# Convolving two chunks of the first tile on TensorE, with the dt projection first and the constants in two groups

## The chip, the cores and the metric

One Trainium2 chip, 8 cores. Each core computes one of the eight images by itself, with the same program. The metric is the device time in microseconds of the slowest core. The engines are TensorE (PE in the profile; its weight loads are PEld), VectorE (DVE), ScalarE (ACT), GpSimd (POOL) and SyncE (SP, which issues the transfers).

## What is computed

A group normalisation (32 groups; its helper is not part of the text below), a Mamba-2 block and a second stage of box sums. What matters here is the start of the block:

```python
zxbcdt = xf @ W_in                                   # x: 4096 tokens x 384 per image
z, xBC, dt = split(zxbcdt)                           # 768, 768 + 32, 12 columns
dt = softplus(dt + dt_bias)
xBC = silu(conv3x3_depthwise(xBC) + b_conv)          # 'SAME', on the 64 x 64 image
y = ssd(x_inner * dt, -exp(A_log) * dt, B, C)        # scan over all tokens, 12 heads
y = layernorm(y + x_inner * D) * silu(z)
out = y @ W_out
```

## The kernel before

An image is cut into eight tiles of 8 rows (512 tokens), a tile into four slots of 128 tokens. The 768 channels of x_inner are six chunks of 128 partitions; B and C are a seventh, small one ("bc"). The loop `walk_scan` runs the 32 slots. While the slots of tile t run, tile t+1 is projected and convolved in pieces between them. The first tile has no tile ahead of it, so its projection and its whole convolution stand in the setup, in front of the loop, with the normalisation, the split of the weights into a high and a low part, and dt for all tokens. Each engine runs its own list of instructions in the order written, with semaphores between the lists.

The setup goes like this. SyncE issues x, then the constants of the normalisation, then all other constants, which count on one semaphore, `consts_loaded` (L360). TensorE, ScalarE and GpSimd wait for all of them. VectorE takes statistics of x (L1169) and normalises it (L1176, six instructions). TensorE projects chunk 0 of tile 0 (`first_proj`, L515), then dt for all tokens in two groups of four tiles (`dt_project`, L604), which ScalarE copies out and TensorE turns (`dt_transpose`, L612). VectorE then computes softplus in 21 dependent steps (L1211 to L1230) with one Exp on ScalarE between the fourth and the fifth. ScalarE's operations all stand on L843, so they are told apart by tiles.

The depthwise convolution has nine taps per chunk. ScalarE stores a projected chunk into `conv_in` (`store_xbc`) and makes the first tap (`first_tap`). For chunks 0, 1, 4 and 5 VectorE adds the other eight (`conv`, L1130, one SCALAR_TENSOR_TENSOR each). For chunks 2 and 3 (`FIRST_POOL`) ScalarE makes each product into `x_dt` (`products`) and GpSimd adds it (L449). VectorE then does bc (`bc_conv`, L1146 and L1149), and ScalarE applies Silu to each chunk and to bc (`silu`). Slot 0 on TensorE begins with `move_c` (L554) and waits for all seven Silus; its transposes with C (L702) wait for ScalarE's copy `cz`, which stands behind ScalarE's table load for Exp. GpSimd also makes the first decay masks (`mask_decays`, L436), for which softplus must be through.

TensorE's three sums of decays (L638) have ScalarE's three exponentials behind them (`to_from`, `e_total`). Before the loop, ScalarE also stores chunks 0 and 1 of tile 1 with their halo rows and makes their first taps.

Of the kernel before, what the change touches and what calls it, by code (L numbers as in the profile page):

```python
# [63 lines left out]
FIRST_POOL = 2, 3  # L64
FIRST_STEPS = len(FIRST_POOL) * (TAPS - 1)

# [36 lines left out]
CONSTS = ["neg_a", "after", "w_xbc", "w_bc", "w_dt", "w_conv", "b_conv", "dt_bias", "ident", "upto", "ones",  # L103
          *(f"w_z{k}" for k in range(KC)), "d_chan", "head_mask", "c_sel", "pair_mask", "chan", "w_out"]
# [18 lines left out]
def build(nc, A):  # L123
    with ExitStack() as ctx:
# [81 lines left out]
        w_z = [y[:], x_dt[:, 0], x_dt[:, 1]]  # L206
# [46 lines left out]

        def l1_sums(i):

            return (ring_banks, y_sums)[i % 2]
# [5 lines left out]
        consts_loaded = sem("consts_loaded")  # L262
        setup_done = sem("setup_done")
# [77 lines left out]
        conv_first_tile_product = sem("conv_first_tile_product")  # L341

# [44 lines left out]
        def _(e):  # L387
# [39 lines left out]
            e.wait_ge(consts_loaded, 16 * len(CONSTS))  # L427
            e.tensor_tensor(d_diag[:], ident[:].unsqueeze(1).to_broadcast([P, ZC, P]),
# [12 lines left out]
            added = 0  # L441
            for n, c in enumerate(FIRST_POOL):
                acc = conv_out[:, 0, c]
                e.wait_ge(conv_first_tap, c + 1)
                for tap in range(1, TAPS):
                    e.wait_ge(conv_first_tile_product, n * (TAPS - 1) + tap)
                    if added:
                        e.wait_ge(conv_first_tile_added, added)
                    e.tensor_tensor(acc, acc, x_dt[:, tap % 2, 0:TT], ALU.add).then_inc(conv_first_tile_added, 1)  # L449
                    added += 1  # L450
                if n == 0:
                    e.wait_ge(softplus_step, SP_STEPS)
                    for j in range(2):
                        mask_decays(j)
# [38 lines left out]
        def _(e):  # L493
# [16 lines left out]
            def first_proj(c):  # L510

                if c > 1:
                    e.wait_ge(xbc_stored, START + (c - 1) * 2)
                for k in range(KC):
                    mm = e.matmul(proj[c % 2][:], w_xbc[:, k, c * P:(c + 1) * P], xb[:, k, W:W + TT],  # L515
                                  start=(k == 0), stop=(k == KC - 1))
                mm.then_inc(xbc_projected, 1)

            def in_proj(tile, c):
# [4 lines left out]
                e.wait_ge(xbc_stored, START + (tile * XC + c) * 2)  # L524
                parts = ((w_xbc_hi, x_hi), (w_xbc_hi, x_lo), (w_xbc_lo, x_hi))
                for n, (w, x) in enumerate(parts):
                    for k in range(KC):
                        mm = e.matmul(proj[0][:], w[:, k, c * P:(c + 1) * P], x[:, k], start=(n == 0 and k == 0),  # L528
# [3 lines left out]
            def bc_proj(tile):  # L532

                e.wait_ge(xbc_stored, START + (tile + 1) * XC * 2)
# [22 lines left out]
            def z_proj(t, h, q, outs, halves=(0, 1)):  # L557

                if 0 in halves:
# [54 lines left out]

            first_proj(0)
            e.wait_ge(x_normalised, NORMS)
            for n in range(DT_GROUPS):
                dt_project(n)
# [11 lines left out]
            for c in range(3, XC):  # L630
                first_proj(c)
            bc_proj(0)


            e.wait_ge(softplus_step, SP_STEPS - 2)
            e.wait_ge(row0_stored, 1)
            for mask, bank in ((upto[:], y_sums[:, 0]), (after, y_sums[:, 1]), (ones, ring[0])):
                e.matmul(bank[:, 0:NSUB * HEADS], mask, a_dt, start=True, stop=True).then_inc(a_summed, 1)  # L638
# [199 lines left out]
        def _(e):  # L838
# [6 lines left out]
            def store_xbc(t, c, halo):  # L845

                if halo:
                    e.wait_ge(conv_tap, (t - 1) * TPT + (c // 2 + 1) * TPP)
# [3 lines left out]
                act(conv_in[:, c, 2:ROWS + 2, 1:W + 1], proj[c % 2 if t == 0 else 0][:].rearrange("p (r w) -> p r w", w=W), ACT.Copy  # L852
# [585 lines left out]
```

## Time and profile before

| what | us |
| --- | --- |
| median of 3 runs (lowest 914.72, highest 996.83) | 915.1 |
| the profiled execution, its own time | 915.67 |
| its span, first to last instruction (slowest core, core 0) | 913.9 |
| spans of the other cores | 910.7 to 913.2 |
| busy: TensorE / VectorE / ScalarE / GpSimd | 812.8 / 735.5 / 557.4 / 387.8 |
| granted TensorE clock, mean over the cores | 0.961 to 0.965 |

The profiled execution's own time is 1.8 us more than its span; sums worked out from the trace are made against the own time and then set against the median. All times in rows are from the span's start. The shares of busy time are means over the whole span. The setup is its first eighth, and the engines take turns there, so the setup is read from the chain of waits and from the timelines.

### The profile page before, as it was taken

How to read it: one execution, taken by the hardware profiler on the slowest of the kernel's cores; microseconds unless marked ns; L12 is line 12 of the kernel's file. 1: busy time of each engine (PE TensorE's matmuls, PEld its weight loads, DVE VectorE, ACT ScalarE, POOL GpSimd, SP SyncE). 2: the span in 40 equal slices, each digit the busy share in tenths (PEclk: the TensorE clock that was granted, in tenths of full speed). 3: DMA queues.
4: the chain of work that ended last, by engine and by line, in shares of the span. 5: the costliest groups of instructions: out<-in, count | busy, mean ns of one | idle time of the engine just before them, and what ended most of it. 6: DMA issues, size and time to landing. Idle time of an engine off the chain costs nothing.

```text
span 913.9 us, 15114 instructions; the slowest of 8 cores (910.7 to 913.9 us)
## 1 busy us (share of the span) xinstructions
PE 812.8 (89%) x5690; PEld 698.5 (76%) x5690; DVE 735.5 (80%) x1128; ACT 557.4 (61%) x1080; POOL 387.8 (42%) x397
## 2 busy tenths in 40 slices
PE   0394398999999999999999999999999898699996
PEld 0242286888888888888888888888878787599995
DVE  4689889979889898989888898989895431378996
ACT  0145547685766776576766766675755553188885
POOL 2119226345444444444453455344534521046655
PEclk9997599999999999999999999999999998699998
DMA  8600000000000000000000000000000000001111
GB/s 264 209 1 0 1 1 1 1 19 1 18 1 19 1 19 18 2 18 2 18 1 18 1 19 17 3 19 1 18 1 19 18 1 23 16 35 66 57 53 70
DMA packets 17911, 24.42 MB, mean 27 GB/s; under 512 B 2832, under 2 KB 14128, under 8 KB 17584
## 3 DMA queue, kind: packets, MB, share of 16 engines
q1 hardware_dynamic: 17840, 23.46, 8.3%
q8 instruction: 46, 0.75, 0.4%
q14 instruction: 25, 0.20, 0.1%
HBM read 17.16 MB, written 6.29 MB: 26 GB/s over the span
## 4 chain that ended last, share of the span: by engine, by line
PE 63%; DVE 25%; issue 3%; SPq 3%; ACT 3%; DMA 1%; POOL 1%; DVEq 0%; POOLq 0%; ACTq 0%
DVE conv_out L1130 12%; PE proj L580 10%; PE proj L528 8%; PE proj L567 8%; PE y_sums L682 7%; PE turned L803 5%; PE y_sums L670 3%; PE y_sums L675 3%; PE ring L724 3%; PE ring L813 3%; DVE bc_acc L1149 3%; PE y_sums L813 2%; PE turned L589 2%; PE turned L697 2%; SPq L360 2%
## 5 line engine op out<-in xcount | busy, mean ns | idle before, releaser
L1130 DVE SCALAR_TENSOR_TENSOR conv_out<-conv_in,w_conv,conv_out 128x512 f32<-128x512 f32 x368 | 324.6, 945 | 0.0
L436 POOL TENSOR_SCALAR_AFFINE_SELECT a_tri<-a_hi 128x512 fp32r<-128x512 f32 x96 | 77.0, 802 | 180.0 <-PE ring L724 180.0
L418 POOL TENSOR_TENSOR gate<-gate,y_affine 128x768 f32<-128x768 f32 x32 | 79.3, 2477 | 120.4 <-ACT y_affine L843 120.4
L580 PE MATMUL proj<-gate,w_out 128*128 128x256 f32 x540 | 127.2, 386 | 0.0
L580 PEld LDWEIGHTS proj<-gate,w_out 128*128 128x128 f32 x540 | 101.4, 192 | 13.5
L682 PEld LDWEIGHTS y_sums<-x_dt,mix 128*128 128x128 f32 x768 | 97.7, 191 | 14.2 <-DVE mix L1293 5.8
L682 PE MATMUL y_sums<-x_dt,mix 128*128 128x64 f32 x768 | 96.5, 269 | 2.1 <-DVE mix L1293 2.1
L843 ACT ACT_TABLE_LOAD x66 | 84.7, 1283 | 2.5 <-PEq L1430 1.3
L1304 DVE TENSOR_TENSOR gained<-ring,pair_mask 96x256 f32<-96x256 f32 x32 | 13.4, 418 | 88.5 <-PE ring L762 88.5
L843 ACT ACTIVATE gate<-proj 128x512 f32<-128x512 f32 x48 | 28.4, 592 | 86.2 <-PE proj L567 86.2
L436 POOL TENSOR_SCALAR_AFFINE_SELECT a_tri<-a_lo 128x512 fp32r<-128x512 f32 x96 | 81.0, 843 | 0.0
L843 ACT ACTIVATE mix<-ring 128x512 f32<-128x512 f32 x96 | 53.7, 592 | 32.6 <-PE ring L724 32.6
L843 ACT ACTIVATE y_affine<-turned,chan 128x128 f32<-128x128 f32 x192 | 70.2, 462 | 1.0 <-PE turned L589 1.0
L1293 DVE TENSOR_TENSOR mix<-mix,bc_m 128x512 f32<-128x512 f32 x96 | 66.1, 740 | 5.1 <-ACT mix L843 5.0
L724 PE MATMUL ring<-a_tri,after_r 128*128 128x512 f32 x192 | 59.4, 419 | 8.4 <-ACT mix L843 5.5
L423 POOL TENSOR_TENSOR xz_lo<-xb,xz_hi 128x768 fp32r<-128x768 f32 x15 | 33.2, 2210 | 79.0 <-ACT xz_hi L843 79.0
L843 ACT ACTIVATE cs<-ring 96x256 f32<-96x256 f32 x32 | 12.2, 381 | 71.4 <-PE ring L732 71.4
L567 PE MATMUL proj<-xz_hi,w_z_hi 128*128 128x256 f32 x288 | 54.1, 296 | 0.0
L803 PE MATMUL turned<-xres,conv_out 128*128 128x128 f32 x384 | 50.2, 282 | 0.4 <-ACT conv_out L843 0.4
L843 ACT ACTIVATE conv_out<-proj 128x384 f32<-128x384 f32 x86 | 36.3, 493 | 22.1 <-PE proj L794 22.1
L567 PE MATMUL proj<-xz_hi,w_z_lo 128*128 128x256 f32 x288 | 49.7, 280 | 0.0
L567 PE MATMUL proj<-xz_lo,w_z_hi 128*128 128x256 f32 x288 | 49.6, 280 | 0.0
(172 smaller groups left out, 1810.5 us busy)
## 6 DMA issues: line engine op xcount, KB each, us to landing
xb<-in_x SPq DMA_DIRECT2D x8, 768.0 KB, 13.3
xres<-in_x SPq DMA_DIRECT2D x16, 384.0 KB, 4.0
out<-gate SPq DMA_DIRECT2D x32, 192.0 KB, 1.9
gate<-in_w_xbc SPq DMA_DIRECT2D x1, 1152.0 KB, 11.2
w_out<-in_w_out SPq DMA_DIRECT2D x1, 1152.0 KB, 10.6
x_dt<-in_w_z SPq DMA_DIRECT2D x2, 384.0 KB, 6.4
y<-in_w_z SPq DMA_DIRECT2D x1, 384.0 KB, 7.8
xres<-in_band_c SPq DMA_DIRECT2D x1, 220.5 KB, 2.7
```

Source lines behind the costliest of these rows:

```text
L418: e.tensor_tensor(v, v, y_affine[:], ALU.mult).then_inc(rows_gated, 1)
L436: e.affine_select(a_tri[:, n % 2, part].rearrange("p (h l) -> p h l", h=HG), a.unsqueeze(2).to_broadcast([P, HG, P]), pattern=[[0, HG], [1 ...
L528: mm = e.matmul(proj[0][:], w[:, k, c * P:(c + 1) * P], x[:, k], start=(n == 0 and k == 0), stop=(n == len(parts) - 1 and k == KC - 1))
L567: mm = e.matmul(proj[1][:, c * HALF:(c + 1) * HALF], w[:, k, (2 * q + c) * P:(2 * q + c + 1) * P], x[:, k], start=(n == 0 and k == 0), sto ...
L580: mm = e.matmul(proj[1][:, n * HALF:(n + 1) * HALF], w_out[:, k, m * P:(m + 1) * P], gate[:, h, k], start=(k == 0), stop=(k == ZC - 1))
L682: return e.matmul(y_sums[:, h // (HEADS // 2), at:at + HD], mix[:, h // HG, (h % HG) * P:(h % HG + 1) * P], x_dt[:, i % 2, h * HD:(h + 1) ...
L724: mm = e.matmul(ring[j % 2], after_r[:], a_tri[:, (s * NG + j) % 2, part], start=(part == 0), stop=(part == 1))
L803: mm = e.matmul(turned[:, n, k * P:(k + 1) * P], src[:, i % 2, k * P:(k + 1) * P], band, start=True, stop=True)
L813: mm = e.matmul(l1_sums(i)[:, n, BAND_LO[k]:BAND_HI[k]], src[:, i % 2, k * P:(k + 1) * P], band_c[:, k, 0:BAND_HI[k] - BAND_LO[k]], start= ...
L843: return e.activation(out, in_, func, **kw)
L1130: e.scalar_tensor_tensor(out=acc, in0=conv_in[:, c, dy:ROWS + dy, dx:dx + W], scalar=w_conv[:, c, tap:tap + 1], in1=acc, op0=ALU.mult, op1 ...
L1293: e.tensor_tensor(v, v, bc_m[:].unsqueeze(1).to_broadcast([P, HG, P]), ALU.mult).then_inc(mix_ready, 1)
```

## The change

- Two chunks of tile 0, 4 and 5 (`FIRST_PE`), are convolved on TensorE: ScalarE multiplies the identity with each of a chunk's nine tap weights, which gives nine 128x128 diagonals a chunk (`first_diag`, in the free half of `conv_out`), and TensorE sums nine matmuls of them with shifted views of `conv_in` into a bank of `turned`. ScalarE's Silu reads that bank. One chunk, 3, is left to ScalarE and GpSimd; chunks 0, 1 and 2 to VectorE, interleaved, and behind bc.
- dt group 0 is projected ahead of chunk 0 of x; x is normalised in two equal halves, and TensorE starts after the first.
- The constants load in two groups with a semaphore each. w_z, in one transfer, goes to `conv_out` in place of `y` and `x_dt`, and is split by one instruction per part.
- The bc projection moves ahead of chunks 4 and 5; the sums of decays between the two chunks' matmuls; chunk 1 of tile 1 gets the second bank of `proj`; its store and that of chunk 0 move behind all Silus.

```diff
-FIRST_POOL = 2, 3
+FIRST_DVE = 0, 1, 2
+FIRST_POOL = 3
+FIRST_PE = 4, 5
...
-CONSTS = ["neg_a", "after", "w_xbc", "w_bc", "w_dt", "w_conv", "b_conv", "dt_bias", "ident", "upto", "ones",
-          *(f"w_z{k}" for k in range(KC)), "d_chan", "head_mask", "c_sel", "pair_mask", "chan", "w_out"]
+CONSTS = ["w_dt", "neg_a", "dt_bias", "ident", "after", "w_xbc", "w_bc", "w_conv", "b_conv", "upto", "ones"]
+LATE_CONSTS = ["w_z", "d_chan", "head_mask", "c_sel", "pair_mask", "chan", "w_out"]
...
+            dt_project(0)
             first_proj(0)
             e.wait_ge(x_normalised, NORMS)
-            for n in range(DT_GROUPS):
-                dt_project(n)
+            dt_project(1)
...
-            for c in range(3, XC):
+            first_proj(3)
+            bc_proj(0)
+            for c in range(4, XC):
                 first_proj(c)
...
+            for n, c in enumerate(FIRST_PE):
+                e.wait_ge(first_diags_ready, n + 1)
+                e.wait_ge(xbc_stored, START + (c + 1) * 2)
+                if n == 1:
+                    e.wait_ge(softplus_step, SP_STEPS - 2)
+                    sum_decays()
+                for tap in range(TAPS):
+                    src = conv_in[:, c, tap // 3:ROWS + tap // 3, tap % 3:tap % 3 + W]
+                    mm = e.matmul(turned[:, n], first_diag[:, n, tap], src, start=(tap == 0), stop=(tap == TAPS - 1))
+                mm.then_inc(conv_first_tile_summed, 1)
+            e.wait_ge(late_consts_loaded, 16 * len(LATE_CONSTS))
...
+            e.wait_ge(dt_transposed, DT_GROUPS)
+            for n, c in enumerate(FIRST_PE):
+                for tap in range(TAPS):
+                    a = act(first_diag[:, n, tap], ident[:], ACT.Identity, scale=w_conv[:, c, tap:tap + 1])
+                a.then_inc(first_diags_ready, 1)
+                if n == 0:
+                    store_xbc(0, 1, False)
+                    e.wait_ge(softplus_step, SP_TO_EXP)
+                    act(sp0[:], sp2, ACT.Exp).then_inc(dt_exp, 1)
+            store_xbc(0, 2, False)
...
+            products(6, TAPS)
+            silu(0, 0, BC)
+            e.wait_ge(conv_first_tile_summed, 1)
+            silu(0, 0, FIRST_PE[0])
+            e.wait_ge(conv_first_tile_added, TAPS - 1)
+            silu(0, 0, FIRST_POOL)
+            e.wait_ge(conv_first_tile_summed, 2)
+            silu(0, 0, FIRST_PE[1])
+            e.wait_ge(conv_tap, TPT)
+            e.sem_inc(conv_first_tap, len(FIRST_PE))
+            for c in FIRST_DVE:
+                silu(0, 0, c)
             for c in range(2):
-                silu(0, 0, c)
-            e.wait_ge(conv_first_tile_added, FIRST_STEPS)
...
+                store_xbc(1, c, True)
+                first_tap(1, c)
...
-            for lo, hi in ((0, 2 * TT), (2 * TT, H * W)):
+            for lo, hi in ((0, H * W // 2), (H * W // 2, H * W)):
...
-            conv(0, 0, 0, 0, TPP)
-            conv(0, 0, 1, 0, TPP, 4)
             bc_conv(0)
+            conv_first_tile()
```

The order on TensorE in the setup, before: from the first projection to the sums of decays (`proj<-xb,gate` is a chunk's projection, `y_sums<-xb,w_dt` the dt projection).

```order
L515 MATMUL proj<-xb,gate 128x512 x3
L604 MATMUL y_sums<-xb,w_dt 32x512 x24
L612 MATMUL turned<-ident,conv_out 128x128 x8
L515 MATMUL proj<-xb,gate 128x512 x6
L627 MATMUL y_sums<-xb,gate 128x64 x18
L515 MATMUL proj<-xb,gate 128x512 x9
L540 MATMUL proj<-xb,w_bc 32x64
```

The same place after the change; `turned<-conv_in,conv_out` are the taps of a chunk by its diagonals.

```order
L619 MATMUL y_sums<-xb,w_dt 32x512 x12
L528 MATMUL proj<-xb,gate 128x512 x3
L619 MATMUL y_sums<-xb,w_dt 32x512 x12
L627 MATMUL turned<-ident,conv_out 128x128 x8
L528 MATMUL proj<-xb,gate 128x512 x6
...
L528 MATMUL proj<-xb,gate 128x512 x6
L665 MATMUL turned<-conv_in,conv_out 128x512 x9
L633 MATMUL y_sums<-y_affine,upto 128x384
...
L665 MATMUL turned<-conv_in,conv_out 128x512 x9
```

Half of dt moved ahead of the first chunk, and eighteen taps came in behind the last two chunks, with the sums of decays between them.

ScalarE's order around the Exp of softplus (`a_lo<-y`), before:

```order
L843 ACTIVATE conv_out<-y_sums 128x512 x2
L843 ACTIVATE a_lo<-y 128x384
L843 ACTIVATE conv_in<-proj 128x8x64 x2
L843 ACTIVATE conv_in<-y_sums 128x4x64
L843 ACTIVATE conv_in<-y_sums 128x2x64
L843 ACTIVATE conv_out<-conv_in,w_conv 128x512 x3
```

And after; `conv_out<-ident,w_conv` are the diagonals.

```order
L872 ACTIVATE conv_out<-y_sums 128x512
L872 ACTIVATE conv_out<-ident,w_conv 128x128 x9
L872 ACTIVATE conv_in<-proj 128x8x64
L872 ACTIVATE a_lo<-y 128x384
L872 ACTIVATE conv_out<-ident,w_conv 128x128 x9
L872 ACTIVATE conv_in<-proj 128x8x64
L872 ACTIVATE conv_in<-y_sums 128x4x64
```

Nine diagonals and one store now stand between the copy of dt and the Exp, nine more behind it.

ScalarE's order from the last Silus to the copy `cz` for which slot 0 waits, before:

```order
L843 ACTIVATE conv_out<-conv_out,b_conv 128x512 x4
L843 ACTIVATE conv_in<-conv_in 128x132
L843 ACTIVATE conv_in<-proj 128x8x64
L843 ACTIVATE conv_out<-conv_in,w_conv 128x512
L843 ACTIVATE conv_out<-conv_out,b_conv 128x512 x2
L843 ACTIVATE bc<-bc_acc,b_conv 128x128
L843 ACT_TABLE_LOAD
L843 ACTIVATE table_probe<-minus_half 128x1
L843 ACTIVATE cz<-ring 128x128
```

And after:

```order
L872 ACTIVATE conv_out<-conv_out,b_conv 128x512 x3
L872 ACTIVATE conv_in<-conv_in 128x132
L872 ACTIVATE conv_in<-proj 128x8x64
L872 ACTIVATE conv_out<-conv_in,w_conv 128x512
L872 ACTIVATE conv_in<-conv_in 128x132
L872 ACTIVATE conv_in<-proj 128x8x64
L872 ACTIVATE conv_out<-conv_in,w_conv 128x512
L872 ACT_TABLE_LOAD
L872 ACTIVATE table_probe<-minus_half 128x1
L872 ACTIVATE cz<-ring 128x128
```

The halo, store and first tap of tile 1's two chunks moved from between the Silus to behind the last one, ahead of `cz`.

## Rows read from the trace of the kernel before

**Rows 1.** The chain of waits: start us, us, what was on it.

```profile
31.01 10.57 DMA w_out<-in_w_out
41.62 5.32 PE proj L515 x6
46.94 5.33 PE y_sums L604 x48
69.56 36.85 DVE conv_out L1130 x32
109.74 0.41 ACT bc L843
112.88 0.59 PE turned L702 x2
...
154.14 2.30 PE proj L545 x24
```

**Rows 2.** VectorE's timeline: start, us, operation, count [idle before and its releaser].

```profile
34.31 7.63 DVE L1176 TENSOR_SCALAR xb<-xb,g_mean,g_rstd 128x1024 f32<-128x1024 f32 x6 [1.05 <-POOL g_rstd L402]
43.86 2.56 DVE L1182 TENSOR_TENSOR w_xbc_lo<-gate,w_xbc_hi 128x2304 fp32r<-128x2304 f32 x1 [1.78 <-ACT w_xbc_hi L843]
47.43 1.76 DVE L1094 TENSOR_TENSOR x_lo<-xb,x_hi 128x1536 fp32r<-128x1536 f32 x1 [0.93 <-ACT x_hi L843]
...
53.72 0.75 DVE L1211 TENSOR_TENSOR a_lo<-turned,dt_bias 128x192 f32<-128x192 f32 x2 [1.05 <-PE turned L612]
...
56.12 0.36 DVE L1218 TENSOR_SCALAR y<-a_lo 128x384 f32<-128x384 f32 x1 [0.66 <-ACT a_lo L843]
```

**Rows 3.** TensorE's timeline (a float32 matmul is two records).

```profile
53.44 5.32 PE L515 MATMUL proj<-xb,gate 128*128 128x512 f32 x12
58.59 4.13 PE L627 MATMUL y_sums<-xb,gate 128*128 128x64 f32 x36
```

**Rows 4.** L1130 alone in three stretches: length, busy, (instructions touched), granted clock, DMA.

```profile
79.52:83.64 4.12, 4.12 (x5) 0.85 0.00 0
83.67:97.05 13.38, 13.38 (x9) 0.65 0.01 2
97.08:106.30 9.22, 9.22 (x15) 0.69 0.00 0
```

**Rows 5.** ScalarE's timeline.

```profile
93.89 0.30 ACT L843 ACTIVATE conv_in<-conv_in 128x132 f32<-128x132 f32 x1
...
95.58 1.28 ACT L843 ACT_TABLE_LOAD   x1
96.88 2.56 ACT L843 ACTIVATE conv_out<-conv_out,b_conv 128x512 f32<-128x512 f32 x4
...
111.56 0.26 ACT L843 ACTIVATE cz<-ring 128x128 f32<-128x128 f32 x1
...
145.23 2.19 ACT L843 ACTIVATE y_affine<-turned,chan 128x128 f32<-128x128 f32 x6
```

**Rows 6.** GpSimd's timeline.

```profile
41.65 1.76 POOL L428 TENSOR_TENSOR d_diag<-ident,d_chan 128x768 f32<-128x768 f32 x1 [7.37 <-DMA w_out<-in_w_out]
66.05 12.98 POOL L449 TENSOR_TENSOR conv_out<-conv_out,x_dt 128x512 f32<-128x512 f32 x8 [22.64 <-ACT x_dt L843]
...
114.69 0.64 POOL L436 TENSOR_SCALAR_AFFINE_SELECT a_tri<-a_hi 128x512 fp32r<-128x512 f32 x1 [18.10 <-PE ring L724]
```

**Rows 7.** Windows: length, then PE, PEld, DVE, ACT, POOL busy; granted clock, DMA share, GB/s.

```profile
42.00:47.00 5.00, 5.00 (x10) 1.60 (x13) 2.72 (x3) 5.00 (x5) 1.40 (x1) 1.00 0.00 1
...
98.60:110.20 11.60, 0.01 (x2) 0.01 (x2) 11.29 (x22) 4.14 (x9) 0.00 (x0) 0.61 0.00 0
110.20:118.00 7.80, 7.80 (x29) 5.90 (x30) 4.98 (x8) 3.01 (x6) 3.31 (x4) 0.50 0.00 0
```

**Rows 8.** SyncE's timeline, and the DMA issues of 15 to 45 us (KB each, us to landing).

```profile
23.45 0.72 SPq L360 DMA_DIRECT2D mix<-in_ones  x1
...
mix<-in_ones SPq DMA_DIRECT2D x1, 64.0 KB, 7.6
```

More of the change, by code:

```diff
@@ L252, in build, with proj_of @@
         y_sums = ctx.enter_context(nc.psum_tensor("y_sums", [P, 2, 512], F32))
+        def proj_of(tile, c):
+            return proj[c % 2 if tile == 0 or (tile == 1 and c == 1) else 0]
         def l1_sums(i):
@@ L527, in in_proj @@
                     for k in range(KC):
-                        mm = e.matmul(proj[0][:], w[:, k, c * P:(c + 1) * P], x[:, k], start=(n == 0 and k == 0),
+                        mm = e.matmul(proj_of(tile, c)[:], w[:, k, c * P:(c + 1) * P], x[:, k], start=(n == 0 and k == 0),
                                       stop=(n == len(parts) - 1 and k == KC - 1))
@@ L532, in bc_proj @@
             def bc_proj(tile):
-                e.wait_ge(xbc_stored, START + (tile + 1) * XC * 2)
+                e.wait_ge(xbc_stored, START + ((tile + 1) * XC if tile else 3) * 2)
                 for k in range(KC):
@@ L613, in dt_transpose, with sum_decays @@
                 mm.then_inc(dt_transposed, 1)
+            def sum_decays():
+                for mask, bank in ((upto[:], y_sums[:, 0]), (after, y_sums[:, 1]), (ones, ring[0])):
+                    e.matmul(bank[:, 0:NSUB * HEADS], mask, a_dt, start=True, stop=True).then_inc(a_summed, 1)
+            dt_project(0)
             first_proj(0)
             e.wait_ge(x_normalised, NORMS)
-            for n in range(DT_GROUPS):
-                dt_project(n)
+            dt_project(1)
             for n in range(DT_GROUPS):
@@ L629, in _ @@
             mm.then_inc(row0_projected, 1)
-            for c in range(3, XC):
+            first_proj(3)
+            bc_proj(0)
+            for c in range(4, XC):
                 first_proj(c)
-            bc_proj(0)
-            e.wait_ge(softplus_step, SP_STEPS - 2)
             e.wait_ge(row0_stored, 1)
-            for mask, bank in ((upto[:], y_sums[:, 0]), (after, y_sums[:, 1]), (ones, ring[0])):
-                e.matmul(bank[:, 0:NSUB * HEADS], mask, a_dt, start=True, stop=True).then_inc(a_summed, 1)
+            for n, c in enumerate(FIRST_PE):
[8 more added lines that the diff above has]
+                mm.then_inc(conv_first_tile_summed, 1)
+            e.wait_ge(late_consts_loaded, 16 * len(LATE_CONSTS))
             for c in range(2):
@@ L1130, in conv, with conv_first_tile @@
                     e.scalar_tensor_tensor(out=acc, in0=conv_in[:, c, dy:ROWS + dy, dx:dx + W],
+                                           scalar=w_conv[:, c, tap:tap + 1], in1=acc,
+                                           op0=ALU.mult, op1=ALU.add).then_inc(conv_tap, 1)
+            def conv_first_tile():
+                for n in range(FIRST_DVE_TAPS):
+                    tap, c = n // len(FIRST_DVE) + 1, FIRST_DVE[n % len(FIRST_DVE)]
+                    if tap == 1:
+                        e.wait_ge(conv_first_tap, c + 1)
+                    else:
+                        e.wait_ge(conv_tap, n - len(FIRST_DVE) + 1)
+                    acc = conv_out[:, 0, c].rearrange("p (r w) -> p r w", w=W)
+                    e.scalar_tensor_tensor(out=acc, in0=conv_in[:, c, tap // 3:ROWS + tap // 3, tap % 3:tap % 3 + W],
                                            scalar=w_conv[:, c, tap:tap + 1], in1=acc,
```

119 lines of the change are left out of this document (56 added, 63 removed).

## The prediction

> **What bounds the kernel now.** I read the chain of waits first, over the stretch before the tile loop, because the change touches nothing behind it: from the first slot on, each engine's rows stand as before. The chain [rows 1] says that the setup takes 110 us of a 913.9 us span, in three links. TensorE and ScalarE wait for the last constant, w_out, until 41.6. Then comes the first projection and the dt projection (to 52.3), and softplus on VectorE (53.72 to 69.56). The longest link is VectorE's 32 convolution taps, 36.85 us, with nine bc taps behind them (3.3 us). The Silu of bc ends at 110.15 and TensorE starts slot 0 then.
>
> The timelines of VectorE, TensorE, ScalarE and GpSimd [rows 2, 3, 5, 6] give the durations, and VectorE's windows by line [rows 4] show that the taps are not all alike. The window of 97.08 to 106.30, where GpSimd is idle, holds 14 whole taps and the tail of one: 0.66 us each. In 83.67 to 97.05, beside GpSimd's adds, eight whole ones: 1.67 each. In 79.52 to 83.64, beside its decay masks, four: 1.04 each. So one add costs VectorE about 1.0 us and one mask 0.38.
>
> The profiled execution took 915.67 us around its span of 913.9; the median of the runs is 915.1, so 0.6 comes off the sum at the end.
>
> **The head: 3.5 us, of which 1.7 stay.** The constants of the early group are the first eleven of before in another order; the last of them, `ones`, was issued at 23.45 and landed 7.6 us later, at 31 [rows 8]. Normalised x is then the later of the two: six instructions of 2048 replace the pieces of 1024 and 3072, so the first half of x is done half-way through 7.63 us, at 38.1 [rows 2]. TensorE starts there with dt group 0. Its first projection before took 5.32 us for one chunk, two later chunks took 5.32 together [rows 1, 3]: it began at the lower of its two levels (1.2 GHz) after eight idle us and rose, though the granted column reads 1.00 there [rows 7]. I expect the same start: dt group 0 at 5.3 (half of 5.33 twice) to 43.4, the projection 2.7 to 46.1, dt group 1 2.7 to 48.8. From there to softplus were 1.45 us (52.27 to 53.72), so 50.2. VectorE is free at 50.0: 0.2 after the normalisation, then subtractions of 2.56, 1.76, about 0.9 and 2.56 [rows 2]; if d_diag (GpSimd, to 43.4, rows 6) holds it up, 51.3.
>
> Softplus stops for an Exp on ScalarE, needed 1.77 us after its start (53.72 to 55.46; VectorE then idles 0.66, rows 2). In the new order nine diagonals and the store of chunk 1 stand ahead of that Exp. A 128x128 activation with a scale out of SBUF is not in the trace; from below the 128x128 copy, 0.26, from above the Silu of bc, 0.41; I take the scaled 128x128 ones, 2.19 for six, near 0.34 each without the last one's tail [rows 1, 5]. Nine are 3.1 (2.3 to 3.7), the store 0.6: the Exp starts at 53.8 (53.0 to 54.4), not at 52.0. VectorE goes on at 54.4, against 56.12. This absorbs a late VectorE, and so 1.8 of the 3.5 us are gone. The Trainium skill, Perfetto Trace Analysis, section Optimizing Scalar/DVE Operations, puts an overhead of some 93 ns on each ScalarE operation in SBUF; with the rest of a 128x512 Silu's 0.64 in proportion, my estimate from it is 0.23 each, 1.0 us less in all, and the sum would be 903.6. No row here shows such an instruction; I keep the rows' value.
>
> **The convolution: from 36.85 us to about 24.** Two of the six chunks leave VectorE and ScalarE for TensorE, one of GpSimd's two chunks goes to VectorE in their place, so VectorE has 24 taps, not 32, and GpSimd 8 adds, not 16 (eight were 12.98 us, rows 6). Softplus after the Exp took 13.4 us (56.12 to 69.56), its last two steps beside GpSimd's first adds; the same here, since the first product comes at 65 again: 67.8. Then nine bc taps 3.4 and 24 taps at 0.66, 15.9: 87.1 without a neighbour. Of the eight adds I count six to seven beside these taps, at 1.0: 6.5. Four masks at 0.38: 1.5. The last tap ends at 95.1. The bounds are all eight adds (96.6) and four (92.6). The Trainium skill, SBUF — State Buffer, section SBUF: two separate sides, has the two engines' shared port as a lock that one instruction keeps to its end; by it a mask alone (0.64, rows 6) and a tap alone would make 1.30 where the row has 1.04, the masks would cost 1.0 us more and the sum be 905.6. The row decides.
>
> Do the other engines keep up? TensorE goes on from 50.0 with two chunks (5.3), the row above the tile (4.1, rows 3), chunk 3 (2.7), the bc projection (2.3 at most, rows 1) and chunks 4 and 5 (5.3), with 0.5 of waiting: 70. A diagonal tap is a float32 matmul of 128x512 like those three a chunk has, 0.89: nine are 8.0, to 78. Three sums of decays, 384 wide and so under 0.89 each, nine more taps: 88. That is 7 us before VectorE is through, and it is the cover under which I cost these 18 matmuls at nothing. ScalarE makes products 6 to 8 only after the exponentials of those sums, which now wait for TensorE until 80; add 8 then ends at 85 to 86, also before 95.
>
> After the last tap three Silus remain on ScalarE, 0.64 each [rows 5], and 0.2 for the two semaphores: slot 0 can start at 97.2, against 110.15. That is 12.9 earlier.
>
> **What comes back at the door: 2.4 us.** Before, the halo, store and first tap of tile 1's chunks 0 and 1 were done while ScalarE waited for VectorE. Now they stand behind the last Silu and ahead of the table load and the cz copy, for which TensorE's transposes wait. One chunk took 1.69 (93.89 to 95.58, rows 5), two 3.4. Before, cz was done at 111.82 and TensorE came for it at 112.88 [rows 1, 5], so 1.0 is slack and 2.4 are late. TensorE idles from 92 to 97. Before, the granted clock was 0.61 over 11.6 idle us, so it fell some 2.6 us into them, and slot 0 ran at 0.50 until 118 [rows 7]; I expect both again, so neither gain nor loss from the clock.
>
> Sum: 12.9 − 2.4 = 10.5; 915.67 − 10.5 = 905.2, less 0.6 is 904.6. Queue order beyond these places: SP issues the same transfers with w_z as one; GpSimd's d_diag waits for the late group as it waited for all; nothing of tile 0's residual moves.
>
> **Rivals.**
> - *TensorE stays at its lower level through the setup, and its taps end last.* Slower. At that level a chunk is 5.3, a diagonal tap 1.77, and everything else doubles: dt ends at 54.0, the chunks and the bc projection at 96, the first nine taps at 112, the sums at 116, the second nine at 132, four Silus at 134.5. That is 24.4 later than before, plus 2.4: 942. It decides from a second tap group that ends at 105 (slot 0 at 107.7 plus the 2.4); if the level falls only from the diagonals on, they end at 106, and the sum is 916, no change. For it: the level does fall in the setup [rows 7]. Against: it rose within 5.3 us of work at 47 and fell only after idling, and the new order leaves no idle stretch between 38 and 88. 0.04 for slower, 0.05 for no change.
> - *The head gains nothing.* Early constants land late, or TensorE is slow to rise: softplus at 53.7, the Exp at 57.3 behind the diagonals, 3.5 later than I say: 908.1. Against: the 31 us landing. 0.15. This is also how the regrouping would fail to do what it says.
> - *GpSimd does not meet VectorE.* If the adds and masks fell outside the taps, 8.0 us more: 896.6. Against: add 3 waits for chunk 5's store at 70, and adds 6 to 8 come at 80; all inside. 0.04.
> - *TensorE starts slot 0 at its higher level.* Slot 0 ran 7.8 us at half [rows 7], half of which would be saved: 900.7. Against: the idling from 92 to 97. 0.07.
>
> **How the numbers follow.** The forecast has 0.65, with its bounds on diagonals and adds from 901.3 to 906.7; with the two neighbours (908.1, 900.7) and something for the loop behind, 899 to 910 holds eight in ten. Two per cent, about what a measurement of this kernel tells from no change, is 18.3 us: faster than 896.8 needs the port rival and more, 0.06; slower than 933.4 only the first, 0.04; within, 0.90.
>
> **What would show it.** Right: dt projected first from 38, softplus resumed at 54 to 55 after the Exp, the last tap near 95, slot 0 at 97, cz near 102, and from there the rows of before some 10 us earlier. The forecast is wrong if the second tap group on TensorE ends after VectorE's taps, if taps beside adds are not 1.67, if the Exp is not behind the diagonals, or if the shift seen at slot 0 is not the shift at the end.

## The result, and the profile after

The changed kernel took 906.02 us (median of four runs, 904.68 to 906.62) beside 914.72 for the kernel before (median of three): the ratio is put at 0.9903, with a 95% interval of 0.989 to 0.9916. That is faster by 1%, and within the 2% taken here as no change; the forecast was 904.6, with 899 to 910 as its range. The profiled execution took 905.44 around a span of 903.6, on core 4. (Executions in which the cores of one die or both ran at a lower clock and longer are left out of all comparisons.)

The chain of waits of core 4, start, length, what, answers to [rows 1].

```profile
31.96 5.21 issue
37.17 5.35 PE y_sums L619 x24
...
68.90 7.73 PE turned L665 x18
...
79.78 11.47 POOL conv_out L462
91.27 0.72 ACT x_dt L872
92.00 1.28 ACT L872
...
94.79 2.50 ACT conv_out L872 x4
97.53 0.61 ACT conv_in L872
...
99.74 0.72 ACT conv_out L872
100.48 1.28 ACT L872
102.20 0.79 PE turned L731 x2
```

VectorE's 36.85 us of taps, the longest link before, are gone from this core's chain. In their place stands a single addition on GpSimd, 11.47 us long, where eight took 12.98 [rows 6]; behind it come ScalarE's product, its table load and the Silus, then tile 1's two stores and first taps, and only then the copy `cz` for which L731 waits. VectorE's timeline of the same core (start, us, engine, line, operation, count, idle time before and its releaser) answers to [rows 2]:

```profile
33.21 7.63 DVE L1223 TENSOR_SCALAR xb<-xb,g_mean,g_rstd 128x2048 f32<-128x2048 f32 x6 [1.05 <-POOL g_rstd L416]
...
53.90 0.36 DVE L1263 TENSOR_SCALAR y<-a_lo 128x384 f32<-128x384 f32 x1 [2.33 <-ACT a_lo L872]
...
66.45 1.17 DVE L1193 TENSOR_SCALAR bc_acc<-bc_in,w_conv 128x128 f32<-128x128 f32 x1
67.66 4.05 DVE L1196 SCALAR_TENSOR_TENSOR bc_acc<-bc_in,w_conv,bc_acc 128x128 f32<-128x128 f32 x8
71.63 18.01 DVE L1177 SCALAR_TENSOR_TENSOR conv_out<-conv_in,w_conv,conv_out 128x512 f32<-128x512 f32 x24
89.56 0.55 DVE L1285 TENSOR_TENSOR y<-y,head_mask 96x384 f32<-96x384 f32 x1
```

VectorE waits 2.33 us for the Exp (0.66 before) and ends its 24 taps at 89.6. GpSimd's timeline of core 4, beside [rows 6]:

```profile
64.73 2.81 POOL L462 TENSOR_TENSOR conv_out<-conv_out,x_dt 128x512 f32<-128x512 f32 x2 [19.95 <-ACT x_dt L872]
70.28 4.89 POOL L462 TENSOR_TENSOR conv_out<-conv_out,x_dt 128x512 f32<-128x512 f32 x3 [2.75 <-ACT x_dt L872]
79.78 14.27 POOL L462 TENSOR_TENSOR conv_out<-conv_out,x_dt 128x512 f32<-128x512 f32 x3 [4.61 <-ACT x_dt L872]
```

Five adds take 1.3 to 1.8 us each. The sixth, 79.78, starts 4.61 us after the fifth has ended, and is not done before VectorE has run out of taps. VectorE's taps in that stretch (windows of L1177; length, busy time with its count, clock, DMA share, GB/s) are undisturbed: fifteen in 9.80 us, the first of them already running when the add starts.

```profile
79.80:89.60 9.80, 9.80 (x15) 1.00 0.00 0
```

Cores 0, 6 and 7 look like that too. On cores 1, 2, 3 and 5 the same add, at the same place in the program, takes its turns. GpSimd's and VectorE's timelines of core 1:

```profile
79.63 5.04 POOL L462 TENSOR_TENSOR conv_out<-conv_out,x_dt 128x512 f32<-128x512 f32 x3 [4.62 <-ACT x_dt L872]
84.62 1.09 POOL L451 TENSOR_SCALAR_AFFINE_SELECT a_tri<-a_hi 128x512 fp32r<-128x512 f32 x1
```

```profile
53.76 0.36 DVE L1263 TENSOR_SCALAR y<-a_lo 128x384 f32<-128x384 f32 x1 [1.38 <-ACT a_lo L872]
...
71.47 22.53 DVE L1177 SCALAR_TENSOR_TENSOR conv_out<-conv_in,w_conv,conv_out 128x512 f32<-128x512 f32 x24
93.92 0.54 DVE L1285 TENSOR_TENSOR y<-y,head_mask 96x384 f32<-96x384 f32 x1
```

Here the last tap ends at 94.0 and VectorE is what slot 0 waits for, as forecast. TensorE's timeline of core 4 answers to [rows 3]:

```profile
37.17 5.35 PE L619 MATMUL y_sums<-xb,w_dt 128*32 128x512 f32 x24 [5.21 <-issue]
42.45 3.18 PE L528 MATMUL proj<-xb,gate 128*128 128x512 f32 x6
45.56 2.78 PE L619 MATMUL y_sums<-xb,w_dt 128*32 128x512 f32 x24
...
68.74 7.89 PE L665 MATMUL turned<-conv_in,conv_out 128*128 128x512 f32 x18
...
78.40 7.89 PE L665 MATMUL turned<-conv_in,conv_out 128*128 128x512 f32 x18
...
97.34 0.65 PE L567 MATMUL ring<-bc,c_sel 32*32 32x128 f32 x8 [6.86 <-ACT conv_out L872]
...
102.20 0.79 PE L731 MATMUL turned<-cz,bc 32*128 32x128 f32 x2 [2.17 <-ACT cz L872]
```

Dt group 0 runs at half the rate of group 1 (5.35 beside 2.78), the two tap groups end at 76.6 and 86.3, and slot 0 starts at 97.34 after 6.86 idle us. ScalarE's timeline of core 4, beside [rows 5], has the diagonals at 0.30 each and the Exp between them:

```profile
49.75 2.74 ACT L872 ACTIVATE conv_out<-ident,w_conv 128x128 f32<-128x128 f32 x9 [0.75 <-PE turned L627]
52.40 0.59 ACT L872 ACTIVATE conv_in<-proj 128x512 f32<-128x512 f32 x1
52.88 0.52 ACT L872 ACTIVATE a_lo<-y 128x384 f32<-128x384 f32 x1
```

The windows of core 4, beside [rows 7] (length, then PE, PEld, DVE, ACT, POOL busy; granted clock, DMA share, GB/s), show the clock fall again while TensorE idles, and slot 0 begin at the lower level (1.2 GHz):

```profile
92.00:97.00 5.00, 0.00 (x0) 0.00 (x0) 0.55 (x1) 4.98 (x8) 4.25 (x6) 0.74 0.00 0
97.00:108.00 11.00, 8.48 (x30) 6.35 (x31) 4.88 (x7) 6.39 (x13) 3.76 (x4) 0.50 0.00 0
```

### The profile page after: what moved, and what is told of

It is laid out like the page before. It is cut to its first block, busy times and chain, and to the rows that moved or that the text cites. A ratio compares the mean times of both kernels' runs of the same rounds, so it can differ in the third digit from the quotient of the medians.

```text
span 903.6 us, 15169 instructions; the slowest of 8 cores (900.1 to 903.6 us)
## 1 busy us (share of the span) xinstructions
PE 825.6 (91%) x5726; PEld 703.5 (78%) x5726; DVE 718.4 (80%) x1118; ACT 555.7 (62%) x1086; POOL 384.2 (43%) x389
## 4 chain that ended last, share of the span: by engine, by line
PE 67%; DVE 19%; ACT 4%; issue 4%; POOL 2%; DMA 2%; SPq 1%; DVEq 0%; POOLq 0%; ACTq 0%
PE proj L595 10%; PE proj L541 8%; PE proj L582 8%; DVE conv_out L1164 8%; PE y_sums L711 7%; PE turned L832 5%; PE y_sums L699 3%; PE y_sums L704 3%; PE ring L753 3%; PE ring L842 3%; PE y_sums L842 2%; DVE bc_acc L1196 2%; PE proj L528 2%; DMA xb<-in_x 2%; PE turned L604 2%
## 5 line engine op out<-in xcount | busy, mean ns | idle before, releaser
L1164 DVE SCALAR_TENSOR_TENSOR conv_out<-conv_in,w_conv,conv_out 128x512 f32<-128x512 f32 x336 | 287.9, 920 | 0.0
L595 PEld LDWEIGHTS proj<-gate,w_out 128*128 128x128 f32 x540 | 101.4, 192 | 13.4
L1349 DVE TENSOR_TENSOR gained<-ring,pair_mask 96x256 f32<-96x256 f32 x32 | 13.4, 418 | 89.1 <-PE ring L791 89.1
L872 ACT ACTIVATE y_affine<-turned,chan 128x128 f32<-128x128 f32 x192 | 70.2, 463 | 1.0 <-PE turned L604 1.0
L753 PE MATMUL ring<-a_tri,after_r 128*128 128x512 f32 x192 | 59.3, 418 | 8.4 <-ACT mix L872 5.5
L872 ACT ACTIVATE conv_out<-proj 128x384 f32<-128x384 f32 x86 | 36.3, 493 | 22.2 <-PE proj L823 22.2
```

What stands on the lines that cost most here:

```text
L595: mm = e.matmul(proj[1][:, n * HALF:(n + 1) * HALF], w_out[:, k, m * P:(m + 1) * P], gate[:, h, k], start=(k == 0), stop=(k == ZC - 1))
L753: mm = e.matmul(ring[j % 2], after_r[:], a_tri[:, (s * NG + j) % 2, part], start=(part == 0), stop=(part == 1))
L872: return e.activation(out, in_, func, **kw)
L1164: e.scalar_tensor_tensor(out=acc, in0=conv_in[:, c, dy:ROWS + dy, dx:dx + W], scalar=w_conv[:, c, tap:tap + 1], in1=acc, op0=ALU.mult, op1 ...
```

## The experiments

The cores start the normalisation at 34.1 to 35.2 us of the span before, at 33.2 to 34.6 after, and at 32.9 to 35.4 in the experiments. So the table counts each core's microseconds from the first instruction of its own normalisation (L1223 on VectorE's timeline): least and most of eight cores, and the mean. "Locked" is the number of cores on which add 6 took over 3 us. Times are medians; in parentheses the ratio to the kernel before with its 95% interval, or the number of runs where there is no interval.

| kernel | VectorE goes on after the Exp | last tap ends | slot 0 starts (`move_c`) | its first `mix` on ScalarE | locked | us |
|---|---|---|---|---|---|---|
| before | 19.1–21.8 (20.4) | 69.3–72.1 | 73.1–75.9 (74.5) | 77.6–80.4 (79.0) | 0 | 914.7 |
| after | 19.5–20.7 (19.9) | 55.2–60.9 | 61.9–64.1 (62.8) | 68.8–71.0 (69.7) | 4 | 906.0 (0.989–0.9916) |
| wait_two_back | 19.3–20.6 (20.1) | 55.4–60.7 | 61.7–64.1 (63.3) | 68.6–70.9 (70.2) | 6 | 906.4 (one) |
| shift_add | 19.2–20.4 (19.8) | 55.0–59.5 | 61.7–63.8 (63.1) | 68.6–70.7 (70.0) | 7 | 904.8 (one) |
| shift_add_6 | 19.3–20.7 (20.1) | 55.0–56.4 | 62.7–64.1 (63.6) | 69.6–71.0 (70.5) | 8 | 906.4 (one) |
| shift_add_7 | 19.3–20.7 (19.9) | 54.9–56.4 | 62.6–64.1 (63.3) | 69.5–71.0 (70.2) | 8 | 906.4 (one) |
| no_gpsimd_chunk | 19.2–20.4 (19.8) | 56.5–57.6 | 58.1–59.2 (58.7) | 65.0–66.2 (65.6) | – | 900.3 (two) |
| double_diagonals | 19.4–20.6 (20.1) | 55.1–56.3 | 71.4–72.6 (72.1) | 76.1–77.2 (76.7) | 8 | 911.6 (0.9952–0.9979) |
| exp_first | 19.2–19.4 (19.3) | 55.1–59.8 | 61.7–62.9 (62.2) | 68.6–69.8 (69.1) | 3 | 904.1 (0.9874–0.9903) |
| cz_first | 19.3–20.5 (19.8) | 55.0–60.5 | 62.0–63.9 (62.9) | 66.8–68.6 (67.6) | 5 | 902.5 (0.985–0.9883) |
| wait_all_consts | 21.0–23.6 (22.2) | 56.8–63.9 | 64.5–66.1 (65.2) | 71.4–73.0 (72.1) | 4 | 907.1 (0.9904–0.9937) |
| dt_second | 19.2–20.4 (19.9) | 59.4–60.7 | 61.6–62.9 (62.4) | 68.5–69.8 (69.3) | 0 | 904.3 (0.9868–0.9903) |
| combined | 19.2–19.4 (19.3) | 56.5–56.7 | 58.1–58.3 (58.2) | 62.8–63.0 (62.9) | – | 897.1 (0.9795–0.9825) |

From the first `mix` to the end a core takes 794.3 to 799.3 us (once 792.4), whatever the kernel, and the same core differs by several us from one to the next. After the change it goes with the granted clock over the whole span: 795.5 us on the core with 0.980, 799.0 to 799.3 on those with 0.971 or 0.972. That is why the columns of the setup are read first here, and a difference of under 2 us in the last one alone is not.

**Why the sixth add is locked out: the order of VectorE's waits.** After the change a tap waits three instructions back, in the kernel before two. With two again, a tap can start less early:

```diff
-                        e.wait_ge(conv_tap, n - len(FIRST_DVE) + 1)
+                        e.wait_ge(conv_tap, n - 1)
```

> In the changed kernel GpSimd's sixth add took 11.45 us on four cores (0, 4, 6, 7) and 1.69 on the other four, beside the same row of VectorE taps. Here each tap of the first tile waits for the tap two before it, not three; nothing else differs. Theory A (the add is let in or locked out by the instant at which it arrives in a tap, 0.16 us behind a tap's start in the changed kernel): nothing changes, the cores stay divided, with one or more at some 11 us. Theory B (the kernel before always alternated because each of its taps waited for the one two before; with three chunks the taps leave no opening): every core alternates, no add above 2 us, 1.67 us for a tap beside an add, the last tap 59.8 us behind the start of the normalisation on every core.

Six cores were locked out, two took turns, so the order of the waits is not what lets it happen. Core 7's row has the pattern of core 4 above, 14.26 us for three adds.

```profile
80.83 14.26 POOL L462 TENSOR_TENSOR conv_out<-conv_out,x_dt 128x512 f32<-128x512 f32 x3 [4.61 <-ACT x_dt L872]
```

**The moment at which it comes.** Three one-element activations, 0.094 us each, ahead of product 6 on ScalarE, then six and seven of them:

```diff
+            for n in range(3):
+                act(table_probe[:, 2 * NSUB - 1 - n:2 * NSUB - n], minus_half[:, 0:1], ACT.Exp)
             products(6, TAPS)
```

> Three activations of one element each stand ahead of ScalarE's product 6, some 0.1 us each, so that GpSimd's add 6 comes about 0.3 us later, near the middle of a VectorE tap and not 0.16 us behind its start. Theory A (the instant of arrival decides): the eight cores do the same, all locked out (an add of some 11 us) or all alternating (1.7 us). Theory B (the order of the taps decides, the rest is chance): still divided, near four and four. Neither moves the end by more than 1 us, since the two kinds of core started slot 0 within 1.0 us of each other in the changed kernel.

> Six one-element activations (0.094 us each) ahead of product 6: add 6 should start some 0.70 to 0.73 us after the start of a tap (0.16 in the changed kernel, where 4 of 8 cores and with other waits 2 of 8 alternate; 0.45 with three activations, 1 of 8; 0.60 with the diagonals doubled, 0 of 8). Theory P (the later in a tap the add comes, the likelier it is locked out): locked out on all eight cores, or on seven. Rival Q (the moment within a tap doesn't matter, the outcome is chance): near half of the cores alternate. Rival R (only an add that finds the previous tap just ending gets in, as adds 3 did 0.05 us ahead of an end): all eight alternate. Time as the changed kernel, 904.5 to 907.

> Seven one-element activations ahead of product 6: add 6 should start some 0.05 to 0.09 us after the start of the next tap. Theory P: it alternates on all eight cores, as every add 4 did that started 0.07 us after a tap's start. Rival Q: near half. Rival S (an add gets in only when it follows another add at once, as add 4 did): at 0.07 after a pause it is locked out on most cores. Time 904.5 to 907.

Seven cores of eight were locked out with three, all with six and all with seven. The add started 0.44 to 0.46 us after a tap's start with three. With six and seven it came later than expected, at 0.05 to 0.07 and at 0.15 to 0.16 of the next tap. At 0.15 to 0.17 in the changed kernel and in dt_second, below, it takes its turns on four and on eight cores of eight; at 0.15 to 0.16 in shift_add_7 on none. In exp_first, below, five cores took turns with an add that came 0.27 to 0.59 into a tap. So the theory that the moment within a tap decides (the later, the likelier) fell, and the rival that chance does it evenly isn't met either.

What the kernels share: adds 1 to 5, 7 and 8 never took longer than 1.8 us on any core, and only add 6 did, which comes after a pause of over 4 us in which VectorE had its taps to itself: on 53 of the 80 cores of ten kernels, and on 31 of the 32 on which the activations, or the doubled diagonals below, put it off. On all 53 it ended 1.6 us behind VectorE's last tap, whenever it had started (with the diagonals doubled three taps were left, and it took 3.7 us), so what it waits for is the end of the row. In the kernel before, the ninth add came after such a gap as well, but GpSimd's masks filled it [rows 4], and on none of eight cores was it kept out. Which of two equal cores is locked out stays open. It was worth 1.0 us at slot 0: 61.9 to 62.0 on cores 1, 2 and 5 of the changed kernel, 62.9 to 63.0 on cores 6 and 7, with the same first tap (37.2 to 37.3). From the point where VectorE goes on to `move_c` each locked core of the changed kernel took 43.4 or 43.5 us, each of the others 42.5.

**Without GpSimd's chunk.** Chunk 3 goes to VectorE too, in two pairs of chunks as in the kernel before; ScalarE makes no products, GpSimd no adds, and the Silus of the first pair come ahead of the second pair's end.

```diff
-FIRST_DVE = 0, 1, 2
-FIRST_POOL = 3
+FIRST_DVE = 0, 1, 2, 3
...
-                    tap, c = n // len(FIRST_DVE) + 1, FIRST_DVE[n % len(FIRST_DVE)]
+                    tap, c = n % TPP // 2 + 1, n // TPP * 2 + n % 2
...
```

> Chunk 3 goes to VectorE too, in two pairs of chunks, and GpSimd adds nothing; ScalarE makes no products. Theory of the prediction (an add costs VectorE 1.0 us, so eight adds cost as much as twelve taps): 32 taps at 0.66 are 21.2 us against 24 taps and their neighbours, the end of softplus and the bc taps lose their share of the adds (2 us), the last tap ends some 58 us behind the start of the normalisation, two Silus follow, slot 0 starts at 60 (62 to 64 in the changed kernel): 3 us less, ratio to the changed kernel 0.997. Rival (GpSimd's chunk is worth its neighbours, since a locked-out add costs VectorE nothing): 8 taps more on VectorE, 5.3 us, and the end is 2 to 3 us later than the changed kernel's.

The 32 taps took 21.29 us, 0.665 each, less than the 24 beside GpSimd on core 1. VectorE's timeline of core 2:

```profile
69.73 21.29 DVE L1158 SCALAR_TENSOR_TENSOR conv_out<-conv_in,w_conv,conv_out 128x512 f32<-128x512 f32 x32
```

Slot 0 starts at 58.7 instead of 62.8. GpSimd's eight adds save VectorE eight taps of 0.665, 5.3 us, and yet slot 0 starts 4.1 us earlier without them; the rival, a later end, did not come. Against a core that took turns, 1.7 us are gone ahead of the first tap (the end of softplus and the bc taps), 1.2 from the taps and 0.6 by the one Silu fewer behind the last tap; the lock-out of half of the cores makes most of the other half microsecond. Not all of it is the adds' own: with nothing ahead of them, GpSimd's four masks came beside the bc taps, where the eight of L1177 took 3.83 us, and no longer beside the 32.

**How much TensorE has to spare.** Each diagonal matmul is done twice, the second nine starting the sum again, so the output is the same:

```diff
-                for tap in range(TAPS):
+                for tap in [*range(TAPS), *range(TAPS)]:
```

> TensorE makes each diagonal tap twice (18 matmuls more, 15.8 us at 0.88; the second pass overwrites the first, so the result is the same). Theory (TensorE's taps are hidden behind VectorE's and GpSimd's, with about 8 us to spare before the last Silus): the second group ends 16 us later, near 102 us of the span, slot 0 starts about 8 us later than in the changed kernel, and the time is 7 to 8 us more, 913 to 914. Rival 1 (TensorE's taps already set the end): 15.8 us more, 922. Rival 2 (nothing on TensorE matters here): no change, 906.

TensorE's timeline of core 4; two groups of 15.62 us instead of 7.89:

```profile
69.43 15.62 PE L665 MATMUL turned<-conv_in,conv_out 128*128 128x512 f32 x36
...
86.82 15.62 PE L665 MATMUL turned<-conv_in,conv_out 128*128 128x512 f32 x36
...
106.55 0.42 PE L567 MATMUL ring<-bc,c_sel 32*32 32x128 f32 x8
```

They add 15.5 us, of which slot 0 shows 9.3 (72.1 against 62.8): the cover was 6.2. Now TensorE has no wait ahead of `move_c`, and is itself what slot 0 waits for. The way from `move_c` to the first `mix` is 4.6 us, not 6.9: on core 4 ScalarE had ended its Silus 1.5 us ahead of `move_c` and was among tile 1's stores, so `cz` came 1.5 us sooner behind it, and TensorE's next four matmuls (L753) still ran at the higher level (2.4 GHz), 1.32 us instead of 2.08. So 7.0 us are left at `mix`, and the time is 5.6 longer.

**The Exp ahead of the diagonals.**

```diff
-            e.wait_ge(dt_transposed, DT_GROUPS)
+            e.wait_ge(softplus_step, SP_TO_EXP)
+            act(sp0[:], sp2, ACT.Exp).then_inc(dt_exp, 1)
...
-                    e.wait_ge(softplus_step, SP_TO_EXP)
-                    act(sp0[:], sp2, ACT.Exp).then_inc(dt_exp, 1)
```

> The softplus's exponential is issued ahead of ScalarE's eighteen diagonals (it stood behind nine). Theory (the prediction's head term): the nine diagonals are what made VectorE wait 2.33 us there instead of 0.66, so VectorE resumes 1.5 to 1.7 us earlier after a_lo, every tap and add follows, and TensorE, which has some 7 us to spare before its sums are asked for, hides the later diagonals: slot 0's move_c at 60.2 to 61.5 us behind the start of the normalisation (61.9 to 64.1 now), time 904.0 to 904.8. Rival: VectorE waits for something else that ends at the same moment, or TensorE's later sums take the place: move_c and time unchanged (906), or the gain is under 0.5 us.

VectorE goes on at 19.2 to 19.4 on every core. That is up to 1.4 us earlier than after the change, but only 0.6 on the mean: there ScalarE began its diagonals anywhere between 15.3 and 16.5, as dt group 0 on TensorE took 4.45 to 5.35 us, and the Exp came behind them. The expectation of 1.5 to 1.7 was core 4's. Slot 0 got the 0.6 on the mean (62.2). With an earlier VectorE one more add falls beside its taps, and 24 taps on a core that takes turns last 23.56 us (core 0), not 22.53, but the steps ahead of them are 0.9 shorter for it:

```profile
53.74 0.36 DVE L1262 TENSOR_SCALAR y<-a_lo 128x384 f32<-128x384 f32 x1 [1.06 <-ACT a_lo L872]
...
70.58 23.56 DVE L1176 SCALAR_TENSOR_TENSOR conv_out<-conv_in,w_conv,conv_out 128x512 f32<-128x512 f32 x24
```

So the time came as expected, but not by the way given: `move_c` at 60.2 to 61.5 was missed, and the interval of the time overlaps that of the changed kernel.

**The copy `cz` ahead of tile 1's stores.**

```diff
-            for c in range(2):
-                store_xbc(1, c, True)
-                first_tap(1, c)
...
+                if first:
+                    for c in range(2):
+                        store_xbc(1, c, True)
+                        first_tap(1, c)
```

> Tile 1's two stores and two first taps on ScalarE are issued behind slot 0's cz instead of ahead of it. Theory (the prediction's last term, 'at the door'): they cost TensorE its wait of 2.2 us for cz, so cz starts 3.1 us earlier after the last Silu, the stretch from move_c to slot 0's first mix falls from 6.9 to between 3.9 and 4.8 us, and, as ScalarE has idle time in slot 0, 1.5 to 2.5 us of it are kept: 903.5 to 904.5. Rival: ScalarE's stores then delay slot 0's or slot 1's own exponentials, or tile 1's taps of VectorE start late, and the loop gives it back: the stretch is shorter, but the time stays within 0.6 us of 906.

TensorE's timeline of core 7 has no wait ahead of L731 any more:

```profile
99.34 0.65 PE L567 MATMUL ring<-bc,c_sel 32*32 32x128 f32 x8 [6.85 <-ACT conv_out L872]
...
101.84 0.77 PE L731 MATMUL turned<-cz,bc 32*128 32x128 f32 x2
```

From `move_c` to `mix` it took 4.7 us, 2.2 less, and the time fell by 3.5, with an interval clear of the changed kernel's. The loop gave nothing back; that it took 1.6 less (796.6 on the mean, 798.2 after the change) is within what cores differ by.

**The constants in one group again.** TensorE and ScalarE wait for the late group too before the setup:

```diff
             e.wait_ge(consts_loaded, 16 * len(CONSTS))
+            e.wait_ge(late_consts_loaded, 16 * len(LATE_CONSTS))
```

> TensorE and ScalarE wait at the start of the head for the late group of constants too (the grouping of the constants is undone, the order of the loads stays). Theory (the prediction's head term): the late constants land up to 3.5 us after the first ones on the slowest core, so dt's products, a_lo and all behind start up to 3 us later on such cores; time 907.5 to 909.5. Rival (the head's gain came from dt first alone, or from the constants' order): time unchanged within 0.6 us.

TensorE's first row on core 0 waits for w_out as before, which comes 4.4 us behind the 37.17 of core 4 above, 3.4 if both are counted from the normalisation (ScalarE's wait also keeps back a table load of 1.28 us, but its copy of dt group 1 still waits for TensorE):

```profile
41.59 5.16 PE L620 MATMUL y_sums<-xb,w_dt 128*32 128x512 f32 x24 [8.59 <-DMA w_out<-in_w_out]
```

VectorE goes on 2.3 us later on the mean (22.2 against 19.9), and slot 0 starts 2.4 us later. The time is 1.0 longer, less than expected, and its interval overlaps that of the changed kernel; it is the setup's columns that show the loss.

**The dt projection second again.**

```diff
-            dt_project(0)
             first_proj(0)
+            dt_project(0)
```

> TensorE projects chunk 0 of x ahead of dt group 0 (dt first is undone; the constants keep their two groups). Theory: the head's gain comes from the constants that land early, not from the order on TensorE: chunk 0, both dt groups and the transposes take the same 16 us together in either order, dt's last copy comes at the same time (16.3 to 16.6 us behind the start of the normalisation for a_lo), and the time stays within 0.6 us of the changed kernel's 906.0. Rival (dt first is worth what stands ahead of it): TensorE at its lower level now spends 5.3 us on chunk 0 and then waits or finishes dt up to 2.6 us later, a_lo at 18 to 19, time 907.5 to 908.5.

TensorE's timeline of core 2: the chunk now meets the lower level, and both dt groups run at the higher one, 5.36 us for 48.

```profile
38.87 4.33 PE L528 MATMUL proj<-xb,gate 128*128 128x512 f32 x6 [5.21 <-issue]
43.12 5.36 PE L619 MATMUL y_sums<-xb,w_dt 128*32 128x512 f32 x48
```

VectorE goes on at the same time (19.9), and the time is not longer. It was 1.7 shorter, below the 0.6 either way that was expected; no core was locked out in its profile, but the intervals of the two kernels overlap, and nothing more is read from it.

**Together.** No adds on GpSimd, the Exp first, the stores behind `cz`:

```diff
+FIRST_DVE = 0, 1, 2, 3
...
+            e.wait_ge(softplus_step, SP_TO_EXP)
+            act(sp0[:], sp2, ACT.Exp).then_inc(dt_exp, 1)
...
+                if first:
+                    for c in range(2):
+                        store_xbc(1, c, True)
+                        first_tap(1, c)
...
```

> All 32 taps of chunks 0 to 3 but the first on VectorE, none on GpSimd; softplus's exponential ahead of the diagonals; tile 1's stores and first taps behind cz. If the three gains are separate: 4.5 us at slot 0 without GpSimd's adds (measured), 1.6 from the exponential, 2.2 at the door, so 8 us under the changed kernel, 897 to 899. Rival: TensorE's or ScalarE's diagonals, now later against an earlier VectorE, end last (sums of the second pair after the last tap), or the loop gives part back: 899.5 to 901.

897.1 us, 8.9 under the changed kernel and some 17 under the kernel before (ratio 0.9795 to 0.9825, which leaves open whether it is two per cent). At the first `mix` the three gains add up: 4.2 without the adds, 0.6 from the Exp and 2.1 at the door are 6.9, and 6.9 was measured (69.7 to 62.9). The expectation had 8 there, with 1.6 for the Exp; that the time is nevertheless in its range comes from a loop 2.0 us shorter on the mean, the cause of which stays open. VectorE's and TensorE's timelines of core 3:

```profile
69.63 21.28 DVE L1157 SCALAR_TENSOR_TENSOR conv_out<-conv_in,w_conv,conv_out 128x512 f32<-128x512 f32 x32
```

```profile
92.51 0.42 PE L557 MATMUL ring<-bc,c_sel 32*32 32x128 f32 x8 [1.92 <-ACT conv_out L862]
...
95.16 2.08 PE L743 MATMUL ring<-a_tri,after_r 128*128 128x512 f32 x4
```

All eight cores agree to 0.2 us at `move_c` and at `mix`, where they were 2.2 apart after the change.

## Why the prediction was right, and where not

**The sum.** Forecast were 10.5 us, from 915.67 to 905.2 in the profiled execution. At the first `mix` the means of the cores moved by 9.2 (78.97 to 69.73), the span by 10.3, the median time by 8.7. The profiled execution's extra microsecond is a start of the normalisation that lay at 33.21 on its core, not 34.31.

**The head.** Forecast: softplus resumes at 54.4 rather than 56.12, 1.7 of 3.5 us stay. It resumed at 53.90, which counted from the normalisation is 20.7 against 21.8: 1.1 us on the slowest cores, 0.5 on the mean. That the early constants are what gains is borne out (wait_all_consts); that dt stands first is worth nothing (dt_second). That the Exp is late behind nine diagonals was right in kind: VectorE's wait was 2.33 us on core 4, 1.38 on core 1, and 1.06 with the Exp ahead. Undone, it brought 0.6 at slot 0, about what it had cost on the mean. The diagonals were 0.30 us each. I had 0.34 from the nearest rows. The estimate of 0.23 worked out from the Trainium skill, Perfetto Trace Analysis, section Optimizing Scalar/DVE Operations, was too low for nine in a row (2.74 us), by more than the rows' value was too high (2.07 and 3.1 for nine).

**The convolution: the step that failed.** The term "of the eight adds I count six to seven beside these taps, at 1.0", with add 8 done at 85 to 86 and the last tap at 95.1, was mis-sized on every core, and on half of them turned around. On core 1 the 24 taps took 22.53 us: 15.9 alone, 1.5 for the masks, so five adds at 1.0. Others met VectorE in bc (5.2 us, not 3.4), softplus took 12.5 behind the Exp, not 13.4, and in all it was 40.2 us from there to the last tap, forecast 40.7. On core 4 the last tap ended at 89.6, but GpSimd's sixth add had taken 11.46 us, the eighth ended at 94.05, and ScalarE did the table load and every Silu behind its last product, from 92.00. That GpSimd could be the late one was not among the rivals; taps beside an add that are not 1.67, one of the prediction's own signs of being wrong, came on these four cores. The slot started at 97.34, forecast 97.2; core 1's was 1.1 us earlier, with a normalisation that began 1.1 later. So on half of the cores the forecast start came out by another way than the one given, by luck, and the lock-out made it 1.0 us later than turns would have.

The trace before had only adds that alternate with taps [rows 4, 6]; from it the price of one add was right wherever the engines alternate. The Trainium skill, SBUF — State Buffer, section SBUF: two separate sides, says that whichever engine starts first keeps the shared port for the whole instruction. Alternation agrees with that in kind, not in size: a tap's 0.66 and an add's 1.26 alone would make 1.92, and its row beside adds is 1.67; with a mask's 0.64 they would make 1.30, and the row is 1.04, here as in the kernel before. Both are some 0.25 shorter. The lock-out goes further than one instruction: behind the tap that was running, fourteen more passed ahead of the waiting add (9.80 us in all). The measurement decides in both.

**TensorE's cover.** 18 matmuls, ended at 86.3 (forecast 88), with 6.2 us to spare by double_diagonals (forecast 7). Right, and the rival with TensorE at the lower level through the setup did not come: only dt group 0 ran so.

**The door.** 2.4 us forecast for tile 1's stores ahead of `cz`; 6.9 less 4.5 us from `move_c` to `mix` are 2.4. Moving them behind it gave 2.2 back. Right.

**The clock.** Right: it fell in the idling of 92 to 97, and slot 0 ran at the lower level to 108.

**The rivals.** "GpSimd does not meet VectorE" (896.6) is where the largest gain lay after all, though not by adds that fall outside the taps: with no adds it took 900.3, and with the other two edits 897.1.

## What to carry to other kernels

Work that one engine takes off another is worth what it takes only if the two don't wait for each other: here GpSimd's adds took 5.3 us of taps off VectorE, and slot 0 came 4.1 us earlier without them, the largest single gain. Where a queue makes something for the next stage's first instruction (the Exp behind the diagonals, `cz` behind the stores of a later tile), look for what stands ahead of it that nobody waits for yet; moving it is a change of a few lines. And when an edit moves the end of a chain, compare the cores from a common point inside the program: an engine that looks late on the profiled core was early on half of the others.

## What the runs showed of the hardware that was not expected

An add of GpSimd that comes, after a pause, into a row of VectorE's taps can wait for the whole row: 11.46 us where it takes 1.26 alone and 1.3 to 1.8 in turns. Two cores of one program, whose add starts at the same 0.16 to 0.17 us of the same tap, do either.

TensorE's clock fell after an idle stretch shorter than the 11.6 us of the kernel before [rows 7]. In combined TensorE had been idle for only 1.92 us ahead of L557 at 92.51 on core 3, and the window behind it has a granted clock of 0.58, with four matmuls of L743 in 2.08 us; on core 4 with the diagonals doubled, where no idling preceded `move_c`, the same four took 1.32. On core 1 of combined TensorE idled for 1.04 us, no fall followed in slot 0, and the four took 1.19. The window of core 3:

```profile
92.50:97.00 4.50, 4.49 (x22) 3.35 (x23) 1.63 (x4) 4.36 (x9) 0.54 (x1) 0.58 0.00 0
```
